# Four layer groups in one program: the step orders of the six-layer stage written anew

## The chip, the cores and the metric

The kernel runs as one program on all 8 cores of a Trainium2 chip. Each core computes its own share of the batch and no core waits for another. The metric is the device time of the slowest core in microseconds. The engines of a core are TensorE (PE, matmuls; its weight loads are listed as PEld), VectorE (DVE), ScalarE (ACT), GpSimd (POOL) and SyncE (SP, which here only issues DMAs).

## The reference, cut to what matters

The reference chains four parts: a latent attention, a stack of six attention and feed-forward layers (here called the six-layer stage, `L0_ffn`), a state-space block, and a stack of two such layers (`L1_ffn`). Each core has two sequences of 256 tokens with 128 features. One layer of the six-layer stage computes, in fp32:

```python
h = shift_tokens(x)                       # half of the features come from the token before
q, k, v = split(h @ Wqkv)                 # 16 heads of 64
q, k = l2norm(q) * qs, l2norm(k) * ks
q, k = rotary(q, k)                       # two tables, times the layer's scale rows
o = local_attention(q, k, v)              # windows of 32 tokens, each sees itself and the one before
x = x + o @ Wo
h = layernorm(shift_tokens(x))
a, g = split(h @ W1 + b1)
x = x + (a * gelu(g)) @ W2 + b2
```

## The kernel before, in words

**Blocks and rounds.** The six-layer stage has 12 blocks: 6 layers times 2 sequences. A block has two tiles of 128 tokens. The work of a block is cut into steps, and each engine runs its steps in an order that is written out by hand in the table `ORDER` (line 47). One entry is a kind, the tile within the block and an index: `Q1.3` is step Q, tile 1, index 3. The loop `for n in range(c.N + c.LAG)` runs the whole order once per n (a round). The number of primes behind an entry says how many blocks it lags: in round n, `Q1.3` works on block n, `Q1.3'` on block n-1, `Q1.3''` on block n-2. Entries of blocks outside 0 to 11 are skipped. Nothing else sets the order. The engines meet by semaphores, and every engine takes its queue strictly in order.

**Steps of TensorE** (capital letters): Q a projection of 512 columns (four of queries and keys, then two of values, in the banks `proj0` and `proj1` in turn), R the turning of a rotated query or key tile, S one half of the scores of a tile (`scores_32`; half 0 also writes the mask, only half 1 signals `s_full`), P the turning of the probabilities, V the values (`values_32`), O the turning of the attention's output, W the output projection, N and B the two turnings around the layer norm, F the first and D the second feed-forward product. S and V consist of 64 matmuls of 64x32 tiles each; the others are few and wide.

**Steps of ScalarE**: q squares a projection, v stores values, r stores turned queries or keys, e the exponential, p stores turned probabilities, o stores the turned output, h and x shift the features of the next block and of the feed-forward, n the scaled norm, g the gelu.

**Steps of VectorE**: r sums the squares and multiplies the projection by the two rotary tables (three instructions, lines 956, 962, 963), m takes the maximum off the scores, n divides the attention's output, x adds the residual, l and k are the layer norm, e finishes the hidden layer, y stores the block's result, h shifts it.

**Steps of GpSimd**: a adds the two rotary products, i computes the inverse norms of a tile's heads (14 small instructions, lines 591 and 564 to 571), m multiplies by them, s is the layer norm's root, and t computes the next layer's rotary tables (line 559). t runs for odd blocks only, first waits for the DMA of the layer's scale rows (`w_rows`), and does so in `tables(c, b // B + 1)`.

**SyncE's queue.** For each tile it waits until the values are stored (`v_stored`), issues six or eight copies of value windows (`build_windows`), and then a share of the coming weights (`load_share`). The scale rows of layer L are issued behind the windows of the last tile of layer L-2:

```python
for u in range(c.N * TS):
    build_windows(u)
    if u % T == 3 and 2 <= u // T + 2 < c.LAYERS:
        sp.wait_ge(c.tables, u // T + 2)
        load_rows(u // T + 2)
    load_share(u // T, u % T)
```

**The waits that the steps meet.** R0.0 waits for `roped` (GpSimd's m0.0), S and V of a tile use the banks `sc0`, `sc1` and `ops` in turn and so wait for VectorE's n of the tile before, W1.0 waits for ScalarE's o1.1, Q waits until the bank that it writes has been read (`rotated` or `v_stored` of two projections before), Q0.0 of the next block waits for both h steps, F waits for n and for the hidden step two before.

Of the kernel before, what the change touches and what calls it, by code (L numbers as in the profile page):

```python
# [46 lines left out]
ORDER = {  # L47
    "lb": {
        "pe": """
            D0.1'' P0.0' D0.2'' P0.1' V0.0' Q0.0 R1.0' Q0.1 R1.1' V0.1' R1.2' R1.3' Q0.2 O0.0' S1.0' Q0.3  # L50
            S1.1' O0.1' Q0.4 W0.0' P1.0' P1.1' V1.0' Q0.5 V1.1' O1.0' Q1.0 O1.1' R0.0 W1.0' Q1.1 N0.0' R0.1 Q1.2
            R0.2 R0.3 Q1.3 B0.0' S0.0 F0.0' S0.1 F0.1' F0.2' D0.0' Q1.4 Q1.5""",
        "act": """
            g0.1'' g0.2'' e0.0' e0.1' v1.0' p0.0' h0.0 p0.1' v1.1' q0.0 r1.0' q0.1 r1.1' r1.2' r1.3' q0.2
            o0.0' o0.1' q0.3 e1.0' e1.1' p1.0' p1.1' v0.0 v0.1 o1.0' q1.0 o1.1' x0.0' q1.1 r0.0 r0.1 q1.2 r0.2
            r0.3 q1.3 n0.0' g0.0'""",
        "dve": """
            y0.0'' h0.0 n0.0' n0.1' r0.0 n0.2' n0.3' r0.1 r0.2 m1.0' m1.1' r0.3 n1.0' n1.1' n1.2' n1.3' r1.0
            x0.0' l0.0' r1.1 k0.0' r1.2 r1.3 e0.0' m0.0 m0.1 e0.1' e0.2'""",
        "pool": """  # L60
            m0.1' a0.3' t0.0' m0.2' m0.3' s0.0'' a1.0' a1.1' a1.2' i1.0' a1.3' m1.0' m1.1' m1.2' m1.3' a0.0
            a0.1 a0.2 i0.0 m0.0""",
    },
    "ld": {
        "pe": """
# [1636 lines left out]
```

## Time and profile before

| | us |
|---|---|
| median of 3 runs | 741.05 |
| lowest and highest run | 738.0, 772.32 |
| profiled execution | 741.34 |
| its span on the slowest core (core 1) | 739.6 |
| spans of the eight cores | 731.9 to 739.6 |
| TensorE busy on that core | 666.5 (90%) |
| VectorE, ScalarE, GpSimd busy | 506.3, 405.5, 416.4 |

Times in the rows are microseconds from the span's start. In a timeline row the first number is the start, the second the duration, and the bracket says how long the engine stood idle before and what released it; "issue" means that nothing the profile shows held it. A busy TensorE isn't TensorE at its peak, since matmuls overlap.

### The profile page before, as it was taken

The numbers are of one execution on the slowest core, as the hardware profiler recorded it, in microseconds if no ns is written. First come the engines' busy times: TensorE is split into PE (matmuls) and PEld (weight loads), VectorE is DVE, ScalarE is ACT, GpSimd is POOL, SyncE is SP. The second block draws the span as 40 slices with busy tenths as digits, with TensorE's granted clock in tenths as the row PEclk, the third lists the DMA queues.
The fourth block names the chain that finished last, engine by engine and source line by source line (L and its number), as shares of the span: only waits on it lengthen the run. The fifth ranks groups of instructions, "written<-read, shape, count | busy, mean of one in ns | idle before, by whom it ended". The sixth has DMA issues, their size and how long they took to land.

```text
span 739.6 us, 25065 instructions; the slowest of 8 cores (731.9 to 739.6 us)
## 1 busy us (share of the span) xinstructions
PE 666.5 (90%) x10342; PEld 473.4 (64%) x10342; DVE 506.3 (68%) x1067; ACT 405.5 (55%) x727; POOL 416.4 (56%) x767
## 2 busy tenths in 40 slices
PE   6998889999899989999999999998787978988986
PEld 4776546666666666666666666665767856655665
DVE  4675577878787878787878777775246555676752
ACT  2673265757575757565656666665246114566462
POOL 3001587767777777767767776775026037546530
PEclk9899999999999999999999999999899797999999
DMA  6300711121314131413232222111030030000000
GB/s 153 95 3 2 186 43 42 43 78 47 108 43 121 51 105 46 116 51 105 56 108 73 83 56 71 46 39 46 2 114 1 1 94 2 1 1 1 3 1 15
DMA packets 35217, 41.58 MB, mean 56 GB/s; under 512 B 6520, under 2 KB 19872, under 8 KB 35104
## 3 DMA queue, kind: packets, MB, share of 16 engines
q1 hardware_dynamic: 34672, 39.91, 19.6%
q8 instruction: 83, 1.36, 0.8%
q14 instruction: 30, 0.25, 0.1%
q10 hardware_dynamic: 432, 0.07, 0.1%
HBM read 22.13 MB, written 0.26 MB: 30 GB/s over the span
## 4 chain that ended last, share of the span: by engine, by line
PE 54%; DVE 19%; POOL 13%; issue 7%; ACT 5%; DMA 0%; DVEq 0%; POOLq 0%; ACTq 0%
PE proj L1155 14%; PE sc L1155 12%; PE acc L1155 6%; PE turn L1155 5%; PE turn L1306 4%; PE ops L1155 4%; DVE ssq L956 3%; POOL rcs L597 3%; POOL rcs L584 2%; DVE rcs L963 2%; DVE rcs L962 2%; PE turn L1228 2%; PE turn L1407 2%; DVE a_nmax L900 2%; PE turn L1356 2%
## 5 line engine op out<-in xcount | busy, mean ns | idle before, releaser
L1155 PE MATMUL proj<-wqkv,hT 128*128 128x512 f32 x336 | 178.3, 620 | 15.5 <-DVE rcs L963 8.5
L584 POOL TENSOR_TENSOR rcs<-rcs 128x512 f32<-128x512 f32 x112 | 141.8, 1271 | 64.2 <-DVE rcs L963 62.8
L597 POOL TENSOR_TENSOR rcs<-rcs,inv 128x512 f32<-128x512 f32 x112 | 115.3, 1053 | 1.6
L956 DVE TENSOR_REDUCE ssq<-region 128x8 f32<-128x512 f32 x112 | 75.7, 676 | 46.6 <-PE turn L1306 24.4
L696 ACT ACTIVATE region<-proj 128x512 f32<-128x512 f32 x112 | 66.9, 597 | 55.8 <-PE proj L1155 55.2
L962 DVE TENSOR_TENSOR rcs<-proj,rots 128x512 f32<-128x512 f32 x112 | 76.2, 680 | 0.0
L963 DVE TENSOR_TENSOR rcs<-proj,rots 128x512 f32<-128x512 f32 x112 | 76.1, 680 | 0.0
L1155 PEld LDWEIGHTS proj<-wqkv,hT 128*128 128x128 f32 x336 | 52.9, 191 | 34.1 <-issue 14.8
L638 ACT ACTIVATE oT<-turn 128x512 f32<-128x512 f32 x68 | 40.5, 596 | 57.3 <-PE turn L1407 54.6
L1306 PEld LDWEIGHTS turn<-ident,rcs 128*128 128x128 f32 x448 | 51.9, 142 | 27.6 <-issue 14.2
L1306 PE MATMUL turn<-ident,rcs 128*128 128x128 f32 x448 | 64.7, 277 | 4.6 <-POOL rcs L597 3.9
L1155 PEld LDWEIGHTS sc<-kT,region 64*32 64x32 f32 (+1 forms) x3392 | 51.6, 108 | 24.2 <-issue 22.9
L1155 PE MATMUL sc<-kT,region 64*32 64x64 f32 (+2 forms) x3392 | 59.8, 225 | 5.4 <-issue 5.4
L1155 PEld LDWEIGHTS acc<-oT,wo 128*128 128x128 f32 x448 | 54.1, 196 | 11.5 <-ACT oT L638 10.2
L1155 PE MATMUL acc<-oT,wo 128*128 128x128 f32 x448 | 58.9, 286 | 2.1 <-ACT oT L638 2.1
L1155 PE MATMUL turn<-xnT,w 128*128 128x256 f32 (+1 forms) x192 | 49.3, 393 | 4.8 <-DVE region L1038 2.1
L1155 PEld LDWEIGHTS ops<-v_win,pbuf 64*32 64x32 f32 (+1 forms) x1216 | 37.1, 107 | 22.2 <-issue 13.6
L1155 PE MATMUL ops<-v_win,pbuf 64*32 64x65 f32 (+1 forms) x1216 | 46.6, 224 | 4.9 <-ACT pbuf L638 3.1
L638 ACT ACTIVATE pbuf<-turn 128x512 f32<-128x512 f32 x68 | 39.3, 595 | 17.7 <-PE turn L1383 10.0
L1155 PE MATMUL ops<-v_tile,pbuf 64*32 64x65 f32 (+1 forms) x576 | 48.0, 226 | 1.0 <-ACT pbuf L638 1.0
L729 ACT ACTIVATE pbuf<-pbuf 128x512 f32<-128x512 f32 x64 | 39.1, 628 | 14.4 <-DVE pbuf L989 9.9
L638 ACT ACTIVATE region<-turn 128x512 f32<-128x512 f32 x56 | 33.2, 593 | 16.4 <-PE turn L1306 16.4
(207 smaller groups left out, 1388.5 us busy)
## 6 DMA issues: line engine op xcount, KB each, us to landing
v_win<-v_tile SPq DMA_DIRECT2D x96, 130.0 KB, 2.4
wqkv<-in_L0f_wqkv SPq DMA_DIRECT2D x36, 256.0 KB, 3.4
v_win<-v_tile SPq DMA_DIRECT2D x72, 65.0 KB, 2.1
wo<-in_L0f_wo SPq DMA_DIRECT2D x24, 128.0 KB, 3.9
w<-in_L0f_w SPq DMA_DIRECT2D x6, 341.0 KB
wqkv<-in_L1f_wqkv SPq DMA_DIRECT2D x6, 256.0 KB, 5.6
rows<-in_lb_rows SPq DMA_DIRECT2D x6, 128.0 KB, 4.3
w<-in_L0f_w SPq DMA_DIRECT2D x6, 128.0 KB
```

Of the source, the lines that this page charges most:

```text
L584: pool.tensor_tensor(rc[k % 4], rc[k % 4], rs[k % 4], ALU.add).then_inc(c.summed, 1)
L597: pool.tensor_tensor(v, v, f, ALU.mult).then_inc(c.roped, 1)
L638: return act.activation(out_, in_, ACT.Copy)
L696: act.activation(sq[k % 2], proj[(u * c.J + j) % 2][:], ACT.Square).then_inc(c.sq_ready, 1)
L729: act.activation(p, p, ACT.Exp).then_inc(c.p_ready, 1)
L900: dve.tensor_reduce(a_nmax[n % A_BANKS][:], a_sc[n % A_BANKS][:].rearrange("p (h k) -> p h k", h=2), AX_X, ALU.max, negate=True).then_inc( ...
L956: dve.tensor_reduce(ssq[:, u % 2, 8 * j:8 * j + 8], sq[k % 2].rearrange("p (h d) -> p h d", d=HD), AX_X, ALU.add).then_inc(c.sum_ready, 1)
L962: dve.tensor_tensor(rc[k % 4].rearrange("p (h r d) -> p h r d", r=2, d=HD // 2), q, tab[0], ALU.mult)
L963: dve.tensor_tensor(rs[k % 4].rearrange("p (h r d) -> p h r d", r=2, d=HD // 2), q[:, :, ::-1, :], tab[1], ALU.mult).then_inc(c.rotated, 1)
L1155: return pe.matmul(o, l, r, start=start, stop=stop, skip_group_check=True)
L1228: last = pe.transpose(turn[n % 2][:, i * P:(i + 1) * P], prob[n % NP_][:, i * P:(i + 1) * P], ident[:])
L1306: last = pe.transpose(turn[j % 2][:, i * P:(i + 1) * P], rc[(u * QK + j) % 4][:, i * P:(i + 1) * P], ident[:])
```

## The change

Only the four orders of the six-layer stage change. Each order is also begun at another point of the round, so that many entries carry one prime more or less; that alone moves nothing. What differs once the rounds are laid over each other:

- TensorE: D0.1 and D0.2 come ahead of Q1.5 and ahead of P0.0 and P0.1, which were mixed with them; V0.0 comes behind Q0.0 of the next block; O0.0 and O0.1 stand between S1.0 and S1.1, where Q0.3 stood, and Q0.3 follows S1.1; Q0.4 stands between P1.0 and V1.0, P1.1 behind V1.0; F0.0 and F0.1 stand between S0.0 and S0.1, where F0.0 stood.
- ScalarE: v1.0 ahead of e0.1, h0.0 ahead of p0.0; e1.0 ahead of q0.3, p1.0 ahead of e1.1; r0.0 ahead of x0.0; g0.1 and g0.2 unmoved.
- VectorE: e0.0, e0.1, m0.0, e0.2, m0.1 in place of e0.0, m0.0, m0.1, e0.1, e0.2.
- GpSimd: a1.3 behind m1.1; t behind a0.0 of the block before, where it stood behind a0.3 of its own block.

```diff
 ORDER = {
     "lb": {
         "pe": """
-            D0.1'' P0.0' D0.2'' P0.1' V0.0' Q0.0 R1.0' Q0.1 R1.1' V0.1' R1.2' R1.3' Q0.2 O0.0' S1.0' Q0.3
-            S1.1' O0.1' Q0.4 W0.0' P1.0' P1.1' V1.0' Q0.5 V1.1' O1.0' Q1.0 O1.1' R0.0 W1.0' Q1.1 N0.0' R0.1 Q1.2
-            R0.2 R0.3 Q1.3 B0.0' S0.0 F0.0' S0.1 F0.1' F0.2' D0.0' Q1.4 Q1.5""",
+            Q0.3' W0.0'' P1.0'' Q0.4' V1.0'' P1.1'' Q0.5' V1.1'' O1.0'' Q1.0' O1.1'' R0.0' W1.0'' Q1.1' N0.0''
+            R0.1' Q1.2' R0.2' R0.3' Q1.3' B0.0'' S0.0' F0.0'' F0.1'' S0.1' F0.2'' D0.0'' Q1.4' D0.1'' D0.2''
+            Q1.5' P0.0' P0.1' Q0.0 V0.0' R1.0' Q0.1 R1.1' V0.1' R1.2' R1.3' Q0.2 S1.0' O0.0' O0.1' S1.1'""",
         "act": """
-            g0.1'' g0.2'' e0.0' e0.1' v1.0' p0.0' h0.0 p0.1' v1.1' q0.0 r1.0' q0.1 r1.1' r1.2' r1.3' q0.2
-            o0.0' o0.1' q0.3 e1.0' e1.1' p1.0' p1.1' v0.0 v0.1 o1.0' q1.0 o1.1' x0.0' q1.1 r0.0 r0.1 q1.2 r0.2
-            r0.3 q1.3 n0.0' g0.0'""",
+            e0.0'' v1.0'' e0.1'' h0.0' p0.0'' p0.1'' v1.1'' q0.0' r1.0'' q0.1' r1.1'' r1.2'' r1.3'' q0.2' o0.0''
+            o0.1'' e1.0'' q0.3' p1.0'' e1.1'' p1.1'' v0.0' v0.1' o1.0'' q1.0' o1.1'' r0.0' x0.0'' q1.1' r0.1'
+            q1.2' r0.2' r0.3' q1.3' n0.0'' g0.0'' g0.1'' g0.2''""",
         "dve": """
-            y0.0'' h0.0 n0.0' n0.1' r0.0 n0.2' n0.3' r0.1 r0.2 m1.0' m1.1' r0.3 n1.0' n1.1' n1.2' n1.3' r1.0
-            x0.0' l0.0' r1.1 k0.0' r1.2 r1.3 e0.0' m0.0 m0.1 e0.1' e0.2'""",
+            n0.2'' n0.3'' r0.1' r0.2' m1.0'' m1.1'' r0.3' n1.0'' n1.1'' n1.2'' n1.3'' r1.0' x0.0'' l0.0'' r1.1'
+            k0.0'' r1.2' r1.3' e0.0'' e0.1'' m0.0' e0.2'' m0.1' y0.0'' h0.0 n0.0' n0.1' r0.0""",
         "pool": """
-            m0.1' a0.3' t0.0' m0.2' m0.3' s0.0'' a1.0' a1.1' a1.2' i1.0' a1.3' m1.0' m1.1' m1.2' m1.3' a0.0
-            a0.1 a0.2 i0.0 m0.0""",
+            a1.1'' a1.2'' i1.0'' m1.0'' m1.1'' a1.3'' m1.2'' m1.3'' a0.0' t0.0 a0.1' a0.2' i0.0' m0.0' m0.1'
+            a0.3' m0.2' m0.3' s0.0'' a1.0'""",
     },
```

## Rows read from the trace of the kernel before

**Rows 1.** Windows cut at Q0.5: us, busy us by engine, PE clock, DMA

```profile
375.33:411.13 35.80, 34.63 (x677) 23.77 (x671) 28.48 (x61) 22.91 (x41) 26.23 (x47) 1.00 0.30 81
...
sum 366.42, PE 348.40 PEld 238.37 DVE 288.70 ACT 229.43 POOL 267.89; mean PE 34.84 PEld 23.84 DVE 28.87 ACT 22.94 POOL 26.79
```

**Rows 2.** Timeline of PE: R0.0, W1.0, Q1.3, V0.0's first matmul, Q0.0, R1.0

```profile
342.71 0.66 PE L1306 MATMUL turn<-ident,rcs 128*128 128x128 f32 x4
343.27 2.05 PE L1155 MATMUL acc<-oT,wo 128*128 128x128 f32 x16
...
349.42 1.12 PE L1155 MATMUL proj<-wqkv,hT 128*128 128x512 f32 x2 [0.46 <-DVE rcs L963]
...
359.68 0.24 PE L1155 MATMUL ops<-v_win,pbuf 64*32 64x65 f32 x1
...
360.50 1.10 PE L1155 MATMUL proj<-wqkv,hT 128*128 128x512 f32 x2
361.43 0.60 PE L1306 MATMUL turn<-ident,rcs 128*128 128x128 f32 x4
```

**Rows 3.** Timeline of PE: score halves with an issue gap

```profile
317.12 0.41 PE L1155 MATMUL sc<-kT,region 64*32 64x64 f32 x20 [0.24 <-issue]
...
366.60 0.84 PE L1155 MATMUL sc<-kT,region 64*32 64x64 f32 x64
367.37 1.13 PE L1155 MATMUL proj<-wqkv,hT 128*128 128x512 f32 x2
...
369.77 0.32 PE L1155 MATMUL sc<-kT,region 64*32 64x64 f32 x8 [0.56 <-issue]
...
514.92 0.81 PE L1155 MATMUL sc<-kT,region 64*32 64x64 f32 x59 [2.18 <-issue]
```

**Rows 4.** The page: engines' busy us and instructions; DMA queue, packets, MB, share

```profile
PE 666.5 (90%) x10342; PEld 473.4 (64%) x10342; DVE 506.3 (68%) x1067; ACT 405.5 (55%) x727; POOL 416.4 (56%) x767
...
q8 instruction: 83, 1.36, 0.8%
```

**Rows 5.** Timeline of DVE: first instruction of n0.0, n0.1, r0.1, r0.2, m1.0, r0.3

```profile
360.58 0.18 DVE L1000 RECIPROCAL rden<-ops 128x4 f32<-128x4 f32 x1 [0.22 <-PE sc L1155]
...
361.14 0.17 DVE L1000 RECIPROCAL rden<-sc 128x4 f32<-128x4 f32 x1
...
365.27 0.68 DVE L956 TENSOR_REDUCE ssq<-region 128x8 f32<-128x512 f32 x1
...
367.05 0.68 DVE L956 TENSOR_REDUCE ssq<-region 128x8 f32<-128x512 f32 x1
...
370.16 0.69 DVE L986 TENSOR_REDUCE nmax<-sc 128x8 f32<-128x512 f32 x1 [1.23 <-PE sc L1155]
...
372.81 0.68 DVE L956 TENSOR_REDUCE ssq<-region 128x8 f32<-128x512 f32 x1
```

**Rows 6.** Timeline of POOL: t, a0.0, the start of i0.0, m0.0

```profile
344.85 1.27 POOL L559 TENSOR_TENSOR rots<-rot,rows 128x512 f32<-128x512 f32 x1
...
364.29 1.27 POOL L584 TENSOR_TENSOR rcs<-rcs 128x512 f32<-128x512 f32 x1 [1.02 <-DVE rcs L963]
...
373.58 0.29 POOL L591 TENSOR_SCALAR ssq<-ssq 128x32 f32<-128x32 f32 x1 [3.31 <-DVE ssq L956]
...
378.24 2.04 POOL L597 TENSOR_TENSOR rcs<-rcs,inv 128x512 f32<-128x512 f32 x2
```

**Rows 7.** Timeline of ACT (a table load, v1.1) and SP (the scale rows)

```profile
356.21 1.28 ACT L729 ACT_TABLE_LOAD   x1
...
360.76 0.59 ACT L638 ACTIVATE v_tile<-proj 128x512 f32<-128x512 f32 x1
...
366.55 0.58 SPq L439 DMA_DIRECT2D rows<-in_lb_rows  x1
```

**Rows 8.** DMA issues around 366.5 and around 221.5: KB each, us to landing

```profile
rows<-in_lb_rows SPq DMA_DIRECT2D x1, 128.0 KB, 3.5
...
rows<-in_lb_rows SPq DMA_DIRECT2D x1, 128.0 KB, 5.0
```

## The prediction

> **What bounds the kernel now.** I read the six-layer stage round by round: one round handles one block (256 tokens of one layer), and the same steps come back every round. The windows view, cut at the start of step Q0.5, gives ten full rounds: 366.4 us together, 36.64 each, the quietest 35.80, with TensorE (PE) busy for 34.8 of the mean round [rows 1]. So PE is nearly full, at the upper clock level (2.4 GHz, granted 1.00), and no order of steps can bring much more than the idle of PE. The PE timeline shows three kinds of idle. First, a chain of small waits: W1.0 waits for ScalarE's copy of O1.1, and the chain W1.0, residual, N0.0, statistics, rotation of Q1.1, Q1.3 takes 343.27 to 349.42 = 6.15 us [rows 2]. Second, R0.0 waits for GpSimd (POOL): i0.0 starts only when the reduction of r0.3 is in, and takes 378.24 - 373.58 = 4.66 us [rows 6]. Third, "issue" gaps inside the narrow matmuls of the second half of the scores: 0.56 us in S1.1 at 369.77 (three rounds of the ten have such a gap there), 0.24 us in S0.1 at 317.12 (again three rounds), and 2.18 us in the very last S1.1, where the two halves stand side by side [rows 3].
>
> I split the round at the end of V0.0. **Part A** is from there to the start of R0.0, **part B** from R0.0 to the end of the next V0.0. Before: B is 342.71 to 359.68, plus 0.86 for V0.0's own 64 matmuls up to about 360.54, = 17.83 [rows 2]. The quietest round then leaves A = 35.80 - 17.83 = 17.97.
>
> **The change part by part.** Counted by step, nothing is added or removed, so every gain or loss is a wait.
>
> Part B. V0.0 now comes after Q0.0. Q0.0 starts at 360.50 and costs 0.93 to its follower R1.0 (361.43) [rows 2]; with the switch to narrow matmuls I take 0.96. The other steps of B are permuted (F0.1 ahead of S0.1, D0.1 and D0.2 ahead of Q1.5) and each keeps its own time. Waits that could be new: F0.2 needs e0.0, which is done in time; D0.2 needs e0.2, which now comes after one m0 step and is 0.5 early; P0.1 needs the exponential of m0.1. ScalarE's e0.0 stays pinned behind g0.2 and a 1.28 us table load [rows 7], and P0.1 then waits 0.2 us, about what P0.0 and V0.0 wait now. B after = 16.97 + 0.96 + 0.86 = 18.79.
>
> Part A. PE no longer sets it alone. VectorE (DVE) runs n0.0, n0.1, r0.0, n0.2, n0.3, r0.1, r0.2, m1.0, m1.1, r0.3 with no gap: at present m1.0 starts after a gap of 1.23 for S1.1 [rows 5], and with O0.0 behind S1.0 and Q0.3 behind S1.1, S1.1 ends 7.4 us after V0.0 while DVE is free for m1.0 at 7.7. By start-to-start times: 0.04, four n at 0.56, three rotations at 1.78, two m at 1.33 (372.81 - 370.16 = 2.65 for two), and r0.3's reduce 0.68: 0.04 + 2.24 + 5.34 + 2.65 + 0.68 = 10.95 [rows 5]. Then POOL's i0.0 4.66 and m0.0 1.04, with 0.13 of hand-overs: A after = 16.8 [rows 6]. PE's own way to W1.0 (V1.0 behind Q0.4, P1.1 behind V1.0, ScalarE's o1.1 last) gives 17.25 against 16.8 + 0.49 = 17.3 by POOL, so the two are level and neither has cover.
>
> Quiet round after: 16.8 + 18.8 = 35.6, against 35.80: only 0.2 gained.
>
> **The issue gaps.** PE's instructions come by a queue of their own: 83 packets, 1.36 MB, 16.4 KB each [rows 4], one for every 249 of its 20,684 instructions (the page's counts of matmuls and weight loads), or about 125 matmuls. S1.0 and S1.1 with Q0.3 between run through 122 matmuls in 366.60 to 369.77, and there the gap ended [rows 3]: a packet's worth needs about 3.2 us, else PE stands. Two halves plus one F0.0 (1.0 us) are too fast; two halves with F0.0 and F0.1 between (2.0 us) take 3.2, so the gaps in S0.1 should go: about 0.5 lost three times in ten rounds (the shown one moved the next start by 0.46), 0.15 us a round. For S1 the step between changes from Q0.3 (1.06, 367.37 to its follower) to O0.0 and O0.1 (0.49 + 0.53 = 1.02), so those gaps stay: 0.8 start to start, three in ten rounds, 0.25 a round. The last round gets O0.0 and O0.1 between its halves: 1.0 gained. The Trainium skill, "Runtime: NRT & Kernel Launch", section "Instruction fetch mechanics", says that the refill at a 16 KiB boundary is mostly hidden by the pace of dispatch. The gap of 0.56 us at 369.77 [rows 3] is not hidden. By the page these gaps would not be refills and would stay through the change: 1.5 us more in the sum.
>
> Mean round after: 35.6 + 0.25 + 0.15 for the jitter of N0.0 and V1.1 = 36.0, against 36.64: 0.6 in ten rounds = 6, with the last round 7 us gained.
>
> **The table step.** Step t, which multiplies the rotary tables by a layer's scale rows, moves on POOL from behind a0.3 of its own block to behind a0.0 of the block before, most of a round earlier. It waits for the rows' DMA, and this is issued on SyncE's queue behind the eight window copies that follow v1.1. Here v1.1 ends at 361.35, the rows are issued at 366.55 and land 3.5 us later, 370.05; another time the landing took 5.0 [rows 7, 8]. At present t runs when they have long landed (344.85 [rows 6]) and costs its 1.27 in a stretch with slack. After, POOL arrives at t at about 365.6 (a0.0 364.29 + 1.27 [rows 6]) and stands until 370; behind it in its queue are a0.1, a0.2 and i0.0. Measured from V0.0's end, v1.1 is done at -0.5, the rows at 8.2 to 9.7 or more where SyncE is slower, i0.0 can start 1.27 + 2 x 1.23 later, at 11.9 to 13.4, against 11.1 without the wait. That is 0.8 to 2.9 us; I take 1.7, near the middle as landings differ. R0.0, and with it everything, is late by that. t has this wait four times (layers 2 to 5; layer 1's rows are loaded at the stage's start): 7 us lost.
>
> **Sum.** -7 + 7 = 0 on the profiled execution of 741.3 us (span 739.6; the median shown is 741.05). A refill gap that falls in a round with the wait at t is covered by it, so I take 1 us off: 740.
>
> **Rivals.**
> (1) Forecast, gain and table wait cancel, 736 to 745: chance 0.50.
> (2) The table wait is covered, since the rows land early or PE's way to W1.0 is the later one there. Then the full 7 to 10 us remain: 731 to 735. For it: PE and POOL are level at W1.0. Against: i0.0 is third behind t. Chance 0.23.
> (3) Slower: the table wait at its upper price, 2.9 x 4 = 12 us, decides because R0.0 has no cover, while a refill gap of 0.56 falls in the denser stretch V0.0 to S1.1 in most rounds (10 x 0.5 = 5) instead of three in ten: 741 - 7 + 12 + 4 = 750, 745 to 754. It decides once that stretch runs through 125 matmuls in under 3.2 us outside S1. Chance 0.17.
> (4) DVE's row of ten steps is interrupted less, or the chain W1.0 to Q1.3 shrinks now that ScalarE's r0.0 is ahead of x0.0. Each round then loses most of its idle, 1.3 us or more: 722 to 728. Against: r0.0 stands behind q1.1 now and x0.0 starts the moment the residual is there, so 0 is what I find. Chance 0.05.
> (5) By the page's rule the gaps aren't refills: 742 to 744, inside (1) by time. Chance 0.05, the gaps' regular distance speaks against it.
>
> **Numbers.** Predicted 740. The range 731 to 751 holds (1), (2), (5) and most of (3). Change of over 2% (14.8 us, about what a measurement of this kernel can tell from none): faster 0.06, from (4) and the tail of (2); slower 0.05, the tail of (3); within 0.89.
>
> **What would show it.** After: quiet rounds of 35.5 to 35.7; m1.0 on DVE with no idle before it, and an idle of 2.5 us before n0.0; R0.0 waiting for POOL in every round; no issue gap in S0.1, some in S1.1; POOL idle 4 us before t, "released by the rows' DMA", in four rounds, which are then about 37.3 long. I am wrong if rounds without t are over 36.3 or under 35.2, or if t finds its rows there.

## The result, and the profile after

The changed kernel took 746.1 us (median of 10 runs) against 740.0 for the kernel before on the same chip: a ratio of 1.0081, 95% interval 1.0055 to 1.0107. That is 0.8% or 6 us slower, inside the predicted range (731 to 751) and under the 2% line, but it is a loss where I had forecast that gain and loss cancel. In some executions of either kernel the cores of one die had a lower granted clock and took longer; the ratios and the means over cores below leave these out.

The profiled execution of the changed kernel took 744.4 us. Windows of its slowest core (core 3), cut at Q0.5 as in [rows 1] (us; busy us of PE, PEld, DVE, ACT, POOL; PE clock; DMA share; GB/s):

```profile
117.60:154.04 36.44, 34.72 (x672) 23.82 (x671) 29.39 (x62) 23.01 (x40) 26.00 (x42) 1.00 0.18 47
154.04:193.20 39.16, 34.57 (x673) 23.69 (x671) 29.12 (x62) 23.00 (x40) 27.40 (x52) 1.00 0.25 70
193.20:228.81 35.61, 34.59 (x672) 23.81 (x671) 28.38 (x62) 23.00 (x40) 25.95 (x42) 1.00 0.31 84
228.81:267.02 38.21, 34.77 (x673) 23.70 (x671) 28.39 (x62) 23.00 (x40) 28.03 (x55) 1.00 0.28 76
267.02:304.40 37.38, 34.81 (x673) 23.92 (x671) 28.93 (x62) 22.90 (x40) 26.94 (x46) 1.00 0.29 79
...
340.02:380.64 40.62, 36.87 (x672) 25.22 (x671) 29.45 (x62) 23.00 (x40) 28.66 (x53) 0.96 0.27 73
380.64:416.26 35.62, 34.55 (x672) 23.85 (x671) 28.46 (x62) 22.90 (x40) 24.76 (x42) 1.00 0.30 82
...
sum 371.33, PE 348.88 PEld 239.50 DVE 287.43 ACT 229.84 POOL 266.32; mean PE 34.89 PEld 23.95 DVE 28.74 ACT 22.98 POOL 26.63
```

Read it by quiet and other rounds. The quiet ones are 35.61 to 35.67, against 35.80 in [rows 1]. The second and fourth reach 39.16 and 38.20, the seventh 40.62, two more 37.0 and 37.4, and the first lies between with 36.44. PE does the same work in all of them (34.6 to 34.8, but for the 36.87 of the window with clock 0.96), so the difference is waiting. POOL's timeline in the seventh shows the first thing that is waited for:

```profile
366.86 1.27 POOL L584 TENSOR_TENSOR rcs<-rcs 128x512 f32<-128x512 f32 x1 [1.55 <-DVE rcs L963]
373.27 1.26 POOL L559 TENSOR_TENSOR rots<-rot,rows 128x512 f32<-128x512 f32 x1 [5.13 <-DMA rows<-in_lb_rows]
374.49 2.49 POOL L584 TENSOR_TENSOR rcs<-rcs 128x512 f32<-128x512 f32 x2
377.13 0.29 POOL L591 TENSOR_SCALAR ssq<-ssq 128x32 f32<-128x32 f32 x1
...
381.79 2.04 POOL L597 TENSOR_TENSOR rcs<-rcs,inv 128x512 f32<-128x512 f32 x2
```

L559 is step t. It stands 5.13 us for the scale rows; a0.1, a0.2 and i0.0 (from L591) follow with hardly a gap, so i0.0 has lost all the idle it had for cover in [rows 6] (3.31 us). PE pays at R0.0. Behind this wait of t it hardly does on core 3, since a gap in S1.1 came just ahead; block 2, six blocks earlier in the run, shows the wait by itself:

```profile
157.14 0.65 PE L1407 MATMUL turn<-ident,o_tok 128*128 128x128 f32 x4
159.68 0.66 PE L1306 MATMUL turn<-ident,rcs 128*128 128x128 f32 x4 [1.88 <-POOL rcs L597]
```

And PE's timeline in the 40.62 us window shows the second wait, inside S1.1 (the halves of the scores now stand round O0.0 and O0.1, L1407):

```profile
368.54 0.99 PE L1155 MATMUL sc<-kT,region 64*32 64x64 f32 x64
369.46 1.09 PE L1407 MATMUL turn<-ident,o_tok 128*128 128x128 f32 x8
370.49 0.76 PE L1155 MATMUL sc<-kT,region 64*32 64x64 f32 x53
373.30 0.33 PE L1155 MATMUL sc<-kT,region 64*32 64x64 f32 x11 [2.06 <-issue]
373.56 1.91 PE L1155 MATMUL proj<-wqkv,hT 128*128 128x512 f32 x2
375.27 2.87 PE L1155 MATMUL acc<-oT,wo 128*128 128x128 f32 x16
```

The gap is 2.06 us where [rows 3] had 0.56, and behind it W0.0's 16 matmuls take 2.87 us instead of about 2.05. The clock column says why (same core, same columns as the first view):

```profile
360.00:373.30 13.30, 11.19 (x293) 7.37 (x292) 8.64 (x20) 8.12 (x16) 6.61 (x7) 1.00 0.34 89
373.30:377.00 3.70, 3.70 (x22) 2.58 (x22) 3.23 (x6) 1.12 (x2) 3.68 (x3) 0.56 0.40 111
```

After the idle the granted clock is 0.56 over 3.7 us, which is mostly the lower of the two levels (1.2 GHz). DVE repeats the message: m1.0 waits for S1.1 in such a round,

```profile
373.71 0.69 DVE L986 TENSOR_REDUCE nmax<-sc 128x8 f32<-128x512 f32 x1 [2.26 <-PE sc L1155]
```

while in a quiet round (223.66) it follows r0.2 with no idle. The 1.23 us of [rows 5] also stand behind a gap in S1.1; a round of the kernel before without one had 0.40:

```profile
224.18 0.69 DVE L986 TENSOR_REDUCE nmax<-sc 128x8 f32<-128x512 f32 x1 [0.40 <-PE sc L1155]
```

So three things could hold the loss: t's wait, larger gaps in S1.1, and the clock.

### The profile page after: what moved, and what is told of

It reads as the page before. It is cut to its first block, busy times and chain, and to the rows that moved or that the text cites. A ratio compares the mean times of both kernels' runs of the same rounds, so it can differ in the third digit from the quotient of the medians.

```text
span 742.6 us, 25065 instructions; the slowest of 8 cores (736.5 to 742.6 us)
## 1 busy us (share of the span) xinstructions
PE 662.6 (89%) x10342; PEld 472.6 (64%) x10342; DVE 505.2 (68%) x1067; ACT 406.2 (55%) x727; POOL 415.9 (56%) x767
## 4 chain that ended last, share of the span: by engine, by line
PE 43%; DVE 21%; POOL 15%; issue 12%; ACT 7%; DMA 0%; DVEq 0%; POOLq 0%; ACTq 0%
PE sc L1155 10%; PE proj L1155 9%; PE turn L1155 6%; PE acc L1155 4%; DVE ssq L956 4%; PE ops L1155 3%; PE turn L1306 3%; DVE rcs L962 3%; POOL rcs L584 3%; POOL rcs L597 3%; DVE rcs L963 3%; ACT pbuf L729 2%; DVE a_nmax L900 2%; PE turn L1228 2%; PE acc L1159 2%
## 5 line engine op out<-in xcount | busy, mean ns | idle before, releaser
L1155 PEld LDWEIGHTS acc<-oT,wo 128*128 128x128 f32 x448 | 55.6, 198 | 9.3 <-issue 6.6
L638 ACT ACTIVATE pbuf<-turn 128x512 f32<-128x512 f32 x68 | 39.4, 596 | 35.4 <-PE turn L1356 24.4
L1155 PEld LDWEIGHTS ops<-v_win,pbuf 64*32 64x32 f32 (+1 forms) x1216 | 36.8, 107 | 31.6 <-ACT pbuf L638 27.3
L1000 DVE RECIPROCAL rden<-ops 128x4 f32<-128x4 f32 x64 | 11.6, 181 | 62.4 <-PE sc L1155 54.6
```

The costliest lines, as they stand in the source:

```text
L638: return act.activation(out_, in_, ACT.Copy)
L1155: return pe.matmul(o, l, r, start=start, stop=stop, skip_group_check=True)
```

## The experiments

All ratios are to the kernel before, timed on the same chip. Beside them I give the mean over all eight cores of their spans: before 736.4 us in the first four runs' comparison and 735.9 or 735.7 in the later ones, changed kernel 739.1. This last number comes from a comparison whose kernel before was 2 us faster (740.0 against 742.45), so it can't be set against the other means to a microsecond. The metric is the slowest core's, so it also holds the scatter between cores.

**e1_tback: t alone goes back.**

```
- a0.0' t0.0 a0.1' a0.2' ... a0.3' m0.2'
+ a0.0' a0.1' a0.2' ... a0.3' t0.0' m0.2'
```

> The changed kernel with step t alone put back behind a0.3 of its own block. Theory W (the wait at t for the scale rows makes the change slower): POOL's four waits released by the rows' DMA are gone and the whole loss with them, ratio to the kernel before 0.992 to 0.999. Theory G (the issue gaps in S1.1 have grown from 0.8 to 1.2 to 2.3 us start to start, and there are four or five of them in place of three): only the two rounds whose wait no gap covers get shorter, by 1.7 us each, ratio 1.002 to 1.005, and the gaps in S1.1 of blocks 2, 5, 7 and 10 stay.

Measured: 738.1 us, ratio 0.9934 (0.9909 to 0.9959); mean core 733.0. One step on POOL carries the whole loss: the rest of the change is faster than before by 0.7%. Two of the ten rounds of the profiled core 3, and the sum of all ten:

```profile
154.35:192.16 37.81, 34.60 (x673) 23.71 (x671) 29.12 (x62) 22.98 (x40) 26.22 (x47) 1.00 0.27 73
192.16:227.81 35.65, 34.63 (x673) 23.83 (x672) 28.76 (x62) 22.98 (x40) 27.36 (x48) 1.00 0.32 84
...
sum 364.45, PE 347.25 PEld 238.32 DVE 287.80 ACT 229.69 POOL 267.99; mean PE 34.72 PEld 23.83 DVE 28.78 ACT 22.97 POOL 26.80
```

The stretch with t lost 1.6, 2.6, 2.1 and 1.1 us against the changed kernel (means over eight cores; the windows from block 2 to 3 and 4 to 5, and the pairs 5 to 7 and 7 to 9, since a gap in S1.1 can take a wait's place one window earlier): 7.5 us in all. Against e2's profile below, the same stretches give 5.7.

**e2_rows_early: t stays in its new place, but its rows come earlier.**

```
+ if u % T == 3 and 2 <= u // T + 2 < c.LAYERS:
+     sp.wait_ge(c.tables, u // T + 2)
+     load_rows(u // T + 2)
  build_windows(u)
- (the same three lines behind it)
```

> The changed kernel, t where the change put it, but SyncE issues the scale rows ahead of the eight window copies. The rows then land about 5 us earlier, at about the time POOL reaches t. Theory W: as fast as with t put back, 0.992 to 0.999. Theory G: 1.002 to 1.005. If putting t back and loading early differ by over 0.3%, the wait isn't all that t's place costs.

Measured: 739.5 us, ratio 0.9961 (0.9944 to 0.9977); mean core 733.2. POOL's timeline, the same block as above:

```profile
363.07 1.27 POOL L584 TENSOR_TENSOR rcs<-rcs 128x512 f32<-128x512 f32 x1 [1.54 <-DVE rcs L963]
364.31 1.28 POOL L559 TENSOR_TENSOR rots<-rot,rows 128x512 f32<-128x512 f32 x1
365.96 1.29 POOL L584 TENSOR_TENSOR rcs<-rcs 128x512 f32<-128x512 f32 x1 [0.38 <-DVE rcs L963]
```

t runs with no wait, and the mean core is as in e1 to 0.2 us. By the ratio e2 lies 0.3% above e1, and the two intervals overlap. So no cost of t's place shows beyond that; the wait for the transfer, with the queue behind it, is the price.

**e3_tmove: the kernel before, with t alone in the new place.**

```
- m0.1' a0.3' t0.0' m0.2' ... m1.3' a0.0 a0.1
+ m0.1' a0.3' m0.2' ... m1.3' a0.0 T0.0 a0.1
```

(T is t for the layer after.)

> The kernel before with t alone moved behind a0.0 of the block before. i0.0 would be late by 1.6, 2.6, 1.7 and 0.2 us in the four rounds (rows landed plus t, a0.1, a0.2, against i0.0's start in the profile before). Theory W: ratio 1.007 to 1.010, all of the change's loss or more. Theory G: 1.002 to 1.006, since R0.0 has 0 to 0.3 us of slack there, and no issue gap grows.

Measured: 759.5 us, ratio 1.0174 (1.0123 to 1.0224), above what either theory allowed; mean core 746.8. In the old order the same move costs about 10 us on the mean core, more than in the new one. One pair of cores stands out in the list of cores,

```profile
core 1: 736.5 us, clock 0.986
core 2: 759.0 us, clock 0.948
core 3: 756.0 us, clock 0.947
```

and core 2's windows show where:

```profile
230.00:240.00 10.00, 7.31 (x103) 4.82 (x102) 4.62 (x13) 3.33 (x7) 8.75 (x20) 1.00 0.49 136
240.00:250.00 10.00, 9.84 (x168) 6.70 (x166) 9.47 (x20) 6.31 (x11) 7.58 (x18) 0.82 0.02 6
250.00:400.00 150.00, 146.33 (x2491) 99.37 (x2490) 103.73 (x220) 85.11 (x147) 95.96 (x167) 0.81 0.26 71
```

From 240 to 400 us cores 2 and 3 both have 0.81 of the clock, behind a window with 2.7 us of PE idle. This adds to e3's price, so its ratio is no measure of the wait alone. On the six other cores of this profile the ten rounds took 373.3 us against 364.3 before: 9.0 more without that stretch, where the changed kernel's stretches with t lost 5.7 to 7.5.

**e4_o_between: the kernel before, with O0.0 and O0.1 between the halves of S1.**

```
- Q0.2 O0.0' S1.0' Q0.3 S1.1' O0.1' Q0.4
+ Q0.2 S1.0' O0.0' O0.1' S1.1' Q0.3 Q0.4
```

> The kernel before with one piece of TensorE's order changed: O0.0 and O0.1 between S1.0 and S1.1, Q0.3 behind S1.1. Theory W: no wait at t, quiet rounds 0.1 to 0.3 us shorter, ratio 0.994 to 0.999. Theory G: S1 comes 0.5 us sooner behind V0.1, so each issue gap in S1.1 grows by about 0.5 us and one more appears in block 5; ratio 0.998 to 1.003.

Measured: 742.6 us, ratio 1.0005 (0.9989 to 1.0020); mean core 738.1 against 736.4. The gaps in S1.1 (start to start, mean of eight cores, blocks 2, 7 and 10) went from 0.96, 0.77 and 0.76 us to 1.37, 1.13 and 1.23; the expected one in block 5 didn't appear. One of them on core 6:

```profile
184.59 1.09 PE L1407 MATMUL turn<-ident,o_tok 128*128 128x128 f32 x8
185.62 0.45 PE L1155 MATMUL sc<-kT,region 64*32 64x64 f32 x32
187.43 0.46 PE L1155 MATMUL sc<-kT,region 64*32 64x64 f32 x32 [1.36 <-issue]
```

and the quiet rounds grew from 35.80 to 36.15, with N0.0 8.02 us behind Q0.5 instead of 7.64. My assumption that only the length of the step between counts (1.02 against 1.06 us) is broken here.

**e5_keep_busy and e10_keep_busy4: is it the clock?**

```
+ if narrow and j == 0 and u in (4, 8):      # e10: (4, 8, 12, 16)
+     keep_busy(8, ops)
  pe.wait_ge(c.roped, u * QK + j + 1)
```

> Changed kernel, with eight spare matmuls of 128 columns (about 1.7 us) on TensorE ahead of R0.0's wait in two of the four rounds in which step t waits for its rows (the ones where every core idles 1.6 to 3.0 us before R0.0). Nothing of the computation changes. Theory C (the stall itself is small; a part of its price is that the granted clock falls to 0.5 for 3.4 to 6.8 us after TensorE stood for 2 us): no stretch at 0.5 near 160 and 236 us on any core, those near 301, 309 and 373 stay; the two rounds 3 to 4 are shorter where a core had a fall, about 1 to 1.5 us each on cores 0, 1, 5, 6, and ratio 1.005 to 1.007. Theory W (the wait alone is the price, falls cost nothing since the stretch is not bound by TensorE): falls gone, ratio stays 1.008, rounds 2 to 3 and 4 to 5 stay 38.0 to 40.6.

> As e5_keep_busy (changed kernel, eight spare matmuls ahead of R0.0's wait), now in all four rounds with the wait at t. In e5 the two rounds stayed as long as without the filler (38.1 to 41.1 and 38.0 to 39.5), though the stretches at 0.5 of the clock behind them had gone, while in most of its executions two cores of one die that share a pair showed a mean clock of 0.945 and 15 us more. Theory W: the filler buys nothing, the undisturbed cores stay within 1 us of the changed kernel's 739 plus up to 1.7 us for each of the two rounds in which some cores have no idle time to fill: 739 to 743. Theory P (more work by TensorE makes a pair of cores fall to a lower clock for a longer stretch): again one or two pairs near 0.94, 10 to 20 us above the others, and if the profile catches it a stretch at 0.8 on both cores of the pair at the same time, starting near a transfer-heavy round.

Measured: e5 has a ratio of 1.0217 (1.0179 to 1.0254), e10 a median of 760.9 us. The profile of core 6 round the second wait, first the changed kernel, then e5:

```profile
232.00:235.00 3.00, 0.71 (x7) 0.59 (x6) 0.00 (x0) 0.75 (x2) 2.67 (x6) 1.00 0.64 177
235.00:238.00 3.00, 3.00 (x18) 3.00 (x17) 1.88 (x3) 0.60 (x1) 3.00 (x4) 0.58 0.66 162
```

```profile
232.00:235.00 3.00, 2.89 (x27) 2.70 (x26) 1.10 (x2) 0.60 (x1) 2.97 (x3) 1.00 0.51 137
235.00:238.00 3.00, 2.73 (x16) 1.65 (x15) 2.24 (x9) 1.42 (x3) 2.36 (x3) 1.00 0.69 213
```

With PE filled, the clock stays at 1.00. But the two rounds stay long on the eight cores: 38.1 to 41.1 (38.9 to 40.7 without the filler) and 38.0 to 39.5 (38.0 to 39.5). The falls were a small part of the price in any case: in these two rounds the changed kernel had one on 4 of 16 occasions, and a round with one was 0.8 to 1.4 us longer than the same round of the other cores, 0.5 us on the mean core. Whether the filler bought that back is not shown, since its matmuls also moved the gaps: e5 has one of 0.84 to 1.53 us in S1.1 of block 4 on every core, where the changed kernel had none. Cores with a mean clock of 0.97 or more took 739 us in e5 and 740 in e10, about what the changed kernel's mean core took, as theory W has it. The metric got worse by something else. In seven of e5's eight executions, and in seven of e10's nine, one pair or more (0 and 1, 2 and 3, 4 and 5, 6 and 7) had a mean clock of 0.90 to 0.95 and spans mostly 10 to 20 us above the others; e5's ratio is mostly that of such executions. That is the pattern that theory P named, but not yet its cause: e3 has no spare matmul and shows such a pair in four of its six executions, the changed kernel in none of 11, the kernel before in 3 of the 64 timed with these runs. No profile of e5 or e10 caught it, so that these are stretches at 0.81 as in e3 is likely and not shown.

**e6_shift: where do the gaps in S1.1 come from?** e1 with 31 tiny matmuls more at the program's start (62 in the records).

```
  keep_busy(8, sc[1])
+ for _ in range(31):
+     mm(sc[1][0:32, 0:8], ident[0:32, 0:32], ident[0:32, 0:8])
```

> Changed kernel with t back in its old place (as in e1_tback), and 31 tiny spare matmuls at the program's start, while TensorE waits for its first input: all later instructions sit 62 matmuls further on in PE's instruction stream. Nothing of the computation changes. Theory R (the issue gaps of 1.2 to 1.7 us in S1.1 are refills at fixed distances in the instruction stream): the gaps in S1.1 leave blocks 2, 7 and 10 and turn up in blocks 0, 3, 6, 9 and 11, between matmuls 24 and 63 of the 64; 1.2 us or more each; ratio within 0.3% of e1_tback's 0.993. Theory D (they come from what is late in those blocks, transfers or a busy queue): they stay in blocks 2, 7 and 10.

Measured: ratio 0.9995 (0.9975 to 1.0015). The gaps left blocks 2, 7 and 10 on every core. Core 0 has them in blocks 3, 6 and 9:

```profile
226.08 0.34 PE L1155 MATMUL sc<-kT,region 64*32 64x64 f32 x13 [0.89 <-issue]
...
334.36 0.43 PE L1155 MATMUL sc<-kT,region 64*32 64x64 f32 x26 [1.07 <-issue]
...
443.24 0.64 PE L1155 MATMUL sc<-kT,region 64*32 64x64 f32 x39 [1.67 <-issue]
```

13, 26 and 39 matmuls are left behind the gap: at expected positions 51, 38 and 25 of 64. So they sit at fixed distances in PE's instruction stream: theory R. The kernel before bears it out: the eight gaps inside the scores on its core 1 stand at matmul 1717, 2717, 3091, 5088, 6088, 7085, 8085 and 8709 of the trace, and all distances are multiples of 124.8 to within two. Of the five blocks I named, 0 and 11 showed none, block 9 has one on four cores only, and cores 1 and 6 had one more in block 1. The ratio was not within 0.3% of e1: the small matmuls weren't hidden. The first Q0.5 of the windows came at 123.5 us on the mean core, where e1 had 118.4, which is about e6's distance from e1 (0.6%, 4.5 us).

**e7_q3_between: e1 with O0.0 ahead of S1.0 and Q0.3 between the halves again.**

```
- Q0.2 S1.0' O0.0' O0.1' S1.1'  |  Q0.3' W0.0''
+ Q0.2 O0.0' S1.0'              |  Q0.3' S1.1'' O0.1'' W0.0''
```

> Changed kernel with t back in its old place, and the order of TensorE round the second scores as it was before the change: O0.0 ahead of S1.0, Q0.3 between S1.0 and S1.1, O0.1 behind S1.1. Theory N (what counts at a gap is how many instructions run in how little time: O0.0 and O0.1 bring 8 transposes into the 1.0 us in which Q0.3 brings 4 matmuls): the gaps of 1.22, 1.72 and 1.49 us in S1.1 shrink to 0.7 to 1.0, quiet rounds are 35.6 to 35.9, ratio 0.990 to 0.993. Theory M (only the length of the step between counts, as I had it in the prediction): gaps stay 1.2 to 1.7; then the time can only be lost through o0.0 and o0.1, 0.993 to 0.997.

Measured: ratio 1.0102 (1.0079 to 1.0124); mean core 744.0. The gaps did shrink (0.55, 1.08 and 0.69 us start to start in blocks 2, 7 and 10, means of eight cores, where e1 had 1.45, 1.38 and 1.32), but every round is longer, 36.8 at least on core 3:

```profile
370.90 0.79 PE L1155 MATMUL sc<-kT,region 64*32 64x64 f32 x56
372.38 0.32 PE L1155 MATMUL sc<-kT,region 64*32 64x64 f32 x8 [0.68 <-issue]
372.62 0.66 PE L1407 MATMUL turn<-ident,o_tok 128*128 128x128 f32 x4
373.96 1.27 PE L1155 MATMUL acc<-oT,wo 128*128 128x128 f32 x9 [0.69 <-ACT oT L638]
```

With O0.1 behind S1.1 nothing is left between it and W0.0 (before, Q0.4 was), and W0.0 waits 0.69 us for ScalarE's copy. Theory N's forecast holds for the gaps; its ratio (0.990 to 0.993) missed, since I had overlooked this new wait: in a quiet round W0.0 starts 32.24 us behind Q0.5, in e1 31.15. Together with e4 it says: the exchange of Q0.3 for O0.0 and O0.1 costs 0.4 to 0.6 us at each gap, and taking it back alone in the new order costs more.

Instructions per time is what the traces show, and it can be put as a time: the 125 matmuls ahead of the gap in block 2 take 4.87 us in the kernel before and 4.90 in e7, and 4.36 in e4 and e1 (start to start, core 3). Before, O0.0 stood in that stretch too, ahead of S1.0. So the exchange puts O0.1 (0.53) in place of Q0.3 (1.06), the stretch is 0.5 us shorter, and the gap 0.4 to 0.6 longer. Stretch and gap add up to 5.6 to 5.9 us in block 2 before and in e1 (four cores compared), and to 5.2 to 5.5 in e7.

**e8_wo_early: e1 with the output weights one tile earlier.**

```
- load_o(L + 1, (1,))         # tile 2;  (2, 3) in tile 3
+ load_o(L + 1, (1, 2, 3))
```

> Changed kernel with t back in its old place, and half of the next layer's output weights loaded one tile earlier, so that these transfers do not run beside the scores of blocks 5, 7, 9. Nothing of the computation changes. Theory X (a refill beside a weight load takes longer, its packet 2.05 against 0.9 to 1.4 us): the gap of 1.72 us in block 7 falls to 1.2 or 1.3, rounds with the rows' load 0.3 to 1.0 shorter, ratio 0.990 to 0.993. Theory R (the refill's own length is as it is): 0.993, gaps in blocks 2, 7 and 10 as in e1_tback.

Measured: ratio 0.9959 (0.9941 to 0.9976); mean core 733.3. No gain: the gap in block 7 went down (1.17 us on the mean of eight cores, from 1.38), but one of 0.99 to 1.54 stood in block 5 on six cores, where e1 had 1.26 on two. Theory X isn't borne out in the time.

**e9_f_between: the kernel before, with F0.1 alone between the halves of S0.**

```
- S0.0 F0.0' S0.1 F0.1' F0.2'
+ S0.0 F0.0' F0.1' S0.1 F0.2'
```

> Kernel before with one edit in TensorE's order: F0.1 moves from behind S0.1 to between S0.0 and S0.1, as in the changed kernel. Nothing of the computation changes. My term (refills need time between the halves): the gaps of 0.25, 0.46, 0.46 and 0.84 us in S0.1 go, S0.1 ends 1.0 us later, everything else stays; ratio 0.996 to 0.999 (1 to 2 us gained). Rival: S0.1's end sets m0 on VectorE and with it ScalarE's exponentials and P0.0, so the full 1.0 us or a good part of it is lost every round where a later step has no cover: quiet rounds 36.2 to 36.8 and ratio 1.008 to 1.015.

Measured: 737.5 us, ratio 0.9958 (0.9935 to 0.9981); mean core 732.3 against 735.7. The gaps in S0.1 are gone; all 64 matmuls run in one piece behind the eight of F0.0 and F0.1,

```profile
205.83 1.97 PE L1155 MATMUL turn<-xnT,w 128*128 128x256 f32 x8
207.73 0.86 PE L1155 MATMUL sc<-kT,region 64*32 64x64 f32 x64
```

and a quiet window is

```profile
264.72:300.66 35.94, 34.74 (x676) 23.72 (x671) 28.69 (x61) 22.94 (x41) 27.43 (x48) 1.00 0.31 82
```

The quiet round costs 0.14 more, and still 3 us are gained, twice my 1.5. By the mean core, this one step brings as much as everything in e1. But little of it comes from the gaps in S0.1: over the eight profiled cores the ten rounds fell by 0.5 us only (364.3 to 363.8), and 2.9 us lie in the last round, between the last Q0.5 and the last W1.0. There the kernel before has the gap of [rows 3] in S1.1 (2.18 us idle at 514.92; over 2 us start to start on five cores) and a lower clock behind it, and e9 has none on four cores, 0.42 to 0.46 us on three and 2.40 on one. The last round of core 1 before, then of core 0 in e9, with its S1 in one piece:

```profile
485.37:527.84 42.47, 35.82 (x738) 26.28 (x732) 22.99 (x56) 21.48 (x37) 21.01 (x38) 0.92 0.14 37
```

```profile
481.63:518.96 37.33, 33.12 (x738) 23.62 (x732) 23.10 (x56) 21.55 (x37) 21.01 (x38) 1.00 0.16 42
507.79 1.57 PE L1155 MATMUL sc<-kT,region 64*32 64x64 f32 x128
```

Why one step moved at S0.1 takes this gap away is not shown. So the ratio fell into my range, but mostly by luck: the gaps in S0.1 gave back about 1.9 us in ten rounds, the longer quiet rounds took 1.4 of it, and the rest came from a place that I hadn't named.

## Why the prediction was wrong

What held: quiet rounds 35.6 (35.61 to 35.67); no gap in S0.1 and some in S1.1; m1.0 on DVE with no idle before it in a quiet round; R0.0 waiting for POOL; the step t waiting for its rows in four rounds, 3.8 to 5.6 us. What didn't: rounds with t took 38 to 40.7 where R0.0 waited, not about 37.3, and rounds without t went over my limit of 36.3 wherever S1.1 had a gap, and slightly in the first (36.44). Rival (2), that the wait at t is covered, fell with e1, and rival (4) with the quiet rounds. By the time alone rival (3) came out (745 to 754), but not by its sum: the wait never cost 2.9 us in all four rounds, and the gaps didn't come in most rounds.

The whole run, split by the profiles (mean of eight cores, one execution each, us):

| | before | e1 | changed | e9 |
|---|---|---|---|---|
| up to the first Q0.5 cut | 118.9 | 118.4 | 117.6 | 118.9 |
| the ten rounds | 364.3 | 363.0 | 370.7 | 363.8 |
| from there to the last W1.0 | 40.9 | 38.4 | 39.4 | 38.0 |
| the rest | 210.9 | 211.7 | 211.6 | 210.9 |
| span | 734.9 | 731.5 | 739.3 | 731.6 |

**The failed step is the gain.** I had put 7 us; without t's wait the runs show 4.9 by e1's ratio (3.0 to 6.7), 2.9 by e2's (1.7 to 4.1), and 3.4 or 3.2 on the mean core. I had forecast 6 from the ten rounds and 1 from the last one; the table has 1.3 and 2.5. Two sizes were wrong in the 6.

- "Those gaps stay: 0.8 start to start." They measured 1.45, 1.38 and 1.32 in e1 (means of eight cores; 0.83 before), and 1.21, 1.54, 2.27 and 1.31 in the changed kernel's core 3. The mistake was to compare the steps between the halves by their length alone: the stretch that counts reaches back over O0.0, and it became 0.5 us shorter, as e4 and e7 show. The rule of 3.2 us behind it fails too, since gaps stand behind 125 matmuls that took 4.87 us (block 2) and 6.51 (S0.1 of block 9). My rival (3) had refill losses in it, but as more gaps of 0.56 and not as larger ones.
- The base. 36.64 us was the mean round of the slowest core; over all eight it was 36.43. Part of what I meant to gain was this core's own bad luck: 2.1 us in ten rounds. After, with t back, the eight cores' mean is 36.30 against my 36.0.

The last round went the other way, 2.5 us gained for my 1.0: with the gap of the last S1.1 the lower clock behind it went as well. My 1.0 had no term for the clock.

**The loss** was sized rightly where I had looked, on the mean core: 7 us predicted less 1 for covered waits, 5.7 to 7.5 in the stretches with t. There is some luck in it. The range of 0.8 to 2.9 us for one wait doesn't follow from its own numbers, which end at 13.4 - 11.1 = 2.3, and the waits at R0.0 were uneven: 1.9 and 2.3 us in blocks 2 and 4, 1.2 and 0.7 in blocks 6 and 8 (means of eight cores). On the metric the loss is more, 1.0081 / 0.9934 = 1.5% or 11 us (8 to 14 by the two intervals; 9 against e2). I had no term for the scatter between cores, but how much it adds isn't settled: the slowest core lay 4.4 us above the mean in the changed kernel, 2.8 in e1, 4.3 in e2 and 4.0 in the kernel before, so e1 is the one that stands out. That a gap in a round with t is covered (1 us off) was right in kind: on core 3 in blocks 6 and 8 R0.0 hardly waits, since a gap in S1.1 had come just before.

**The refills.** The Trainium skill, "Runtime: NRT & Kernel Launch", section "Instruction fetch mechanics", has blocks of 16 KiB or 256 instructions, whose refill is mostly hidden. That the gaps are at such a block's distance is shown by e6 and by the matmul counts there, and the distance fits (about 125 matmuls with their weight loads, [rows 4]). "Mostly hidden" fits most of the 83 refills here, and not those that fall inside S1.1, where core 3 stood up to 2.06 us. So rival (5), by which the gaps weren't refills, is wrong.

**Open.** Why one refill costs 0.9 us and another 2.3 at the same step isn't settled: moving the weight loads (e8) shifted the gaps between blocks and didn't shorten them overall. The traces show one part of it: at the gaps on core 1 before, PE goes on 1.3 to 1.6 us after the end of an instruction packet, and what varies is when that packet starts. In the last round it started 3.3 us after the 125 matmuls began there, and 0.9 us after in e9 on core 0, which had no gap. What sets this is open. Nor is it shown what makes a pair of cores fall to 0.81.

The fastest versions are e1 (0.9934) and e9 (0.9958, one step moved); e8 and e2 lie at 0.9959 and 0.9961, and the intervals of all four overlap. Each beats both kernels.

## What to carry to other kernels

When a step is moved forward in an engine's fixed order, look first at the transfer it waits for, and at what stands in its queue: a wait in slack is free, the same wait ahead of a0.1, a0.2 and i0.0 cost about a per cent. Where two dense stretches of small matmuls stand close together, ask how long the whole block of instructions up to the gap takes (here some 125 matmuls), and not only the step between them. Take the base of a sum from all cores, not from the slowest one's worst rounds. And when an edit gains more than its own rounds show, look where in the run the time went: most of e9's gain lay in one round at the stage's end.

## What the hardware showed that I had not expected

- After PE had stood about 2 us, its clock could be at the lower level (0.5) for some microseconds: 0.56 over 3.7 us behind a gap of 2.06 us, 0.58 over 3 us behind a wait of about 2 us at R0.0. It doesn't always fall: in the two rounds with every core waiting 1.6 to 3.0 us at R0.0, it did on 4 of 16 occasions. In e5 filling that wait removed the falls, and no saving shows.
- Both cores of a pair can hold 0.81 of the clock for a long stretch, 160 us in e3, while the six others have 0.99 to 1.00 over the same time. Pairs with a mean of 0.90 to 0.95 came in 14 of 17 executions with spare matmuls (e5 and e10) and in 4 of 6 of e3, which has none.
- The position of a program's instructions in PE's stream decides which rounds have a gap: 31 matmuls added at the start moved those of blocks 2, 7 and 10 to 3, 6 and 9.
